# Two-layer transformer kernel: score matmuls without a reader in the last two groups of each attention

### What does this kernel compute?

```python
attn = jnp.einsum('bhqd,bhkd->bhqk', q, k) * scale      # layer 0; layer 1 normalises q and k first
attn = jax.nn.softmax(attn, axis=-1)
out = jnp.einsum('bhqk,bhkd->bhqd', attn, v)
...
x = x + ga * _L0_attn_ref(h, ...)       # then the experts, then attention of layer 1, then local attention
```

### What was edited?

In groups 6 and 7 of each attention TensorE issues, ahead of every `score_minus_max`, one more matmul of the shape of `score_for_max`: its operands are those of `score_for_max` of the same group and place, its result goes into bank 0 (k = 0, 1) or bank 1 (k = 2, 3). No engine reads it and it raises no semaphore. Ahead of the first one TensorE waits until VectorE has read the last score for a maximum. That is 32 matmuls in each attention, 256 in the four turns.

```diff
+                        def score_unread(n, t, k):
+
+                            if (n, t, k) == (NU - 2, 0, 0):
+                                pe.wait_ge(a_mx, a_count(l, NU, 0))
+                            mm(bank[k // 2][:, :], *score_operands(n, t * GRP + k), start=True, stop=True)
+
...
                                 for k in range(GRP):
                                     if n + 2 < NU and k < 2:
                                         score_for_max(n + 2, t * GRP + k)
+                                    if n + 2 >= NU:
+                                        score_unread(n, t, k)
                                     score_minus_max(n, t, k)
                                     if n + 2 < NU and k >= 2:
                                         score_for_max(n + 2, t * GRP + k)
```

### What did one profiled run look like?

The page is one execution under the profiler, slowest core; times in us unless marked ns, Lnnn a source line. Parts: engine busy times, 40 slices in busy tenths (PEclk is TensorE's granted clock), DMA queues, the critical chain, the costliest instruction groups (busy, mean ns, idle before and its releaser), DMA issues. The chain is left out here.

```text
span 3209.0 us, 37205 instructions
## 1 busy us (share of the span) xinstructions
PE 2613.6 (81%) x12382; PEld 1126.9 (35%) x12382; DVE 1806.1 (56%) x3953; ACT 1655.5 (52%) x3650; POOL 406.1 (13%) x379
## 2 busy tenths in 40 slices
PE   2789988777688998777868899878787899887777
PEld 1224322445322432253522342235452233224444
DVE  2753575655493358556458236764737624657463
ACT  0452256766364326676626433666753632467574
POOL 0101101221000100213001110030301011003120
PEclk9789988898797998889869899899987889889998
DMA  4200110000110011000011020100002001000000
GB/s 167 59 26 24 51 36 6 1 1 4 52 41 21 24 51 41 1 1 1 4 52 41 24 65 7 41 1 1 1 7 78 20 31 55 25 17 1 1 1 30
DMA packets 67480, 88.86 MB, mean 28 GB/s; under 512 B 10848, under 2 KB 45664, under 8 KB 66848
## 3 DMA queue, kind: packets, MB, share of 16 engines
q1 hardware_dynamic: 67280, 86.36, 8.7%
HBM read 56.57 MB, written 28.97 MB: 27 GB/s over the span
## 5 line engine op out<-in xcount | busy, mean ns | idle before, releaser
L1101 ACT ACTIVATE stage_memory<-banks 128x512 f32<-128x512 f32 x1024 | 543.9, 600 | 412.3 <-PE banks L801 409.1
L1397 DVE TENSOR_REDUCE mx<-banks 128x1 f32<-128x512 f32 x896 | 559.7, 682 | 129.3 <-PE banks L788 127.1
L801 PE MATMUL banks<-stage_memory 51*128 51x512 bf16 x1024 | 357.1, 443 | 48.7 <-ACT stage_memory L1101 42.5
L817 PE MATMUL banks<-stage_memory 128*16 128x512 f32 x2048 | 323.5, 710 | 75.0 <-ACT stage_memory L1115 74.5
L788 PE MATMUL banks<-stage_memory 48*128 48x512 bf16 x896 | 340.2, 462 | 37.8 <-DVE mx L1397 17.3
L1123 ACT ACTIVATE stage_memory<-banks 128x512 f32<-128x512 f32 (+1 forms) x216 | 128.1, 595 | 420.6 <-PE banks L873 420.1
L1438 DVE TENSOR_TENSOR stage_memory<-stage_memory,banks 128x512 f32<-128x512 f32 (+1 forms) x216 | 147.4, 685 | 327.4 <-PE banks L880 321.5
L1564 POOL TENSOR_TENSOR rs<-ve,mhalf 128x4 f32<-128x4 f32 x49 | 49.3, 1007 | 1720.2 <-DVE ve L1265 1720.2
L1194 ACT ACTIVATE stage_memory<-banks,lm,nrm 128x192 f32<-128x192 f32 (+1 forms) x512 | 248.9, 513 | 0.2
L861 PE MATMUL banks<-stage_memory,mw 128*128 128x512 f32 (+1 forms) x432 | 228.6, 611 | 18.1 <-DVE stage_memory L1438 18.1
L873 PE MATMUL banks<-H,mw 128*128 128x512 f32 (+1 forms) x432 | 228.8, 611 | 3.1 <-issue 3.1
(11 more groups left out here) (193 smaller groups left out, 4198.9 us busy)
## 6 DMA issues: line engine op xcount, KB each, us to landing
stage_memory<-scr_parts SPq DMA_DIRECT2D x256, 96.0 KB, 2.6
stage_memory<-scr_comb SPq DMA_DIRECT2D x64, 256.0 KB, 3.6
scr_parts<-stage_memory SPq DMA_DIRECT2D x34, 384.0 KB, 2.6
scr_parts<-stage_memory SPq DMA_DIRECT2D x34, 256.0 KB, 2.9
mw<-in_moe_w SPq DMA_DIRECT2D x1, 4900.0 KB, 20.9
scr_parts<-stage_memory SPq DMA_DIRECT2D x34, 128.0 KB, 2.8
fw<-in_ffn_w SPq DMA_DIRECT2D x1, 3114.0 KB, 27.1
stage_memory<-m SPq DMA_DIRECT2D x192, 4.0 KB
```

What stands on the lines that cost most here:

```text
L801: mm(bank[(3, 4, 6)[v % 3]][:, :], kst[rows_k, n, pair, t * 128:(t + 1) * 128], qst[rows_k, n, pair, :], start=True, stop=True).then_inc(s ...
L817: r = mm(bank[5][32 * hh:32 * hh + 16, :], vaug[u][:, t, GRP * g + hh, :], pt[(v + k) % PTB], start=(t == 0), stop=(t == NT - 1))
L1101: fn(pt[v % PTB], bank[(3, 4, 6)[v % 3]][:, :], ACT.Exp, scale=float(DH) ** -0.5) \
L1397: nc.vector.tensor_reduce(mx[n % 2][:, c:c + 1], bank[i % 3][:, :], axis=AX.X, op=ALU.max).then_inc(a_mx, 1)
```

### How long did it take before?

| | us |
|---|---|
| median of 3 runs | 3224.49 |
| lowest and highest run | 3206.31, 3236.93 |
| profiled execution, its own time | 3210.82 |
| profiled execution, span | 3209.0 |
| TensorE matmul busy | 2613.6 (81%) |
| VectorE busy | 1806.1 (56%) |
| ScalarE busy | 1655.5 (52%) |
| mean granted TensorE clock | 0.885 of full speed |

### What was predicted before the run?

In the tails ScalarE's 0.6 us exponentials and its hand-over with TensorE were taken to set the pace. 3224 us + 12 (matmuls and wait) - 20 (clock) = 3216 us, between 3190 and 3250.

### What happened to the run time?

Run time went down by 0.6%.

The changed kernel took 3205.31 us (median of 15 runs, 3196.59 to 3212.20) against 3224.72 us before (15 runs, 3206.31 to 3236.93): ratio 0.994, 95% interval 0.9922 to 0.9958, so about 19 us less. Ratios and the means further down leave out two executions that counted as slow, one of 24 of the kernel before and one of the twelve with narrow matmuls. The profiled execution had a span of 3200.1 us at a mean granted clock of 0.892, against 3209.0 us at 0.885. The profiled execution of the kernel before was one of its faster ones (3210.82 us, 14 under the median), so this pair shows only half of the 19 us.

What follows compares the result with a forecast made beforehand.

Steps and rivals of the forecast that it cites:

- clock won in the first attention's tails: Groups 6 and 7, first attention: unread matmuls hold or regain the clock in part, 5 us off each tail, 20 us.
- matmuls that cost 0.5 us a group: Groups 6 and 7 of both attentions: unread matmuls at full clock add 0.5 us a group, 1 us a tail.
- the new wait at 0.5 us a time: Ahead of each of the eight tails: TensorE's wait on the last maximum adds 0.5 us.
- a denser stretch at 0.83: Before a tail: a stretch denser in TensorE work was granted 0.83, against first-attention tails at 0.75 and 0.60.
- The way to the slower side that the prediction named: Eight tails: clock falls anyway, extra columns paid at half speed, about 6 us net each, 3272 us; over 1% slower 0.10.

### Why the prediction held, and which of its terms were off

The main cause of the outcome is the clock: with the unread matmuls, groups 6 and 7 of the first attention (its tails, one in each of the four turns) spent 32 us at 1.2 GHz in the profiled execution where they had spent 95, and became 25.1 us shorter (145.3 to 120.2 us over the four turns). Over all runs the kernel went from 3224.72 to 3205.31 us, ratio 0.994 (0.9922 to 0.9958), with a mean granted clock of 0.8907, against 0.878 in another set of runs of the kernel before. The same wait without the matmuls made it slower (3243 us, ratio 1.0047). Of the 24 profiled tails that had full-width matmuls without a reader beside the score matmuls, none was granted less than 0.78; of the 24 tails without any, 12 got 0.60 or less.

- The prediction was 3216 us, no change over 1%, from three terms: clock won in the first attention's tails (-20 us), matmuls that cost 0.5 us a group (8 us in all), and the new wait at 0.5 us a time (4 us). The time fell inside its range of 3190 to 3250, and the direction was right; the gain was 19 us where 8 were forecast.
- Where the clock would be won, in the first attention's tails: right. With the matmuls in the first attention alone the kernel took 3201 us (ratio 0.9929), with those in the second alone 3221 us (0.9996). The prediction gave as a sign a denser stretch at 0.83; that one lies before a tail of the second attention. The stretches before the first attention's tails had 0.90 to 0.95, which would have been the better support.
- How much: too small. About 87 us less half clock in an execution, at an estimated 0.37 us each, are worth some 32 us over the whole kernel, not 20. The prediction gave each of the four tails 5 us; in the profiled pair they won 4.9, 6.5, 5.1 and 8.6 us. What it did not look at was how long a fall lasts. One of the tails at 0.60 ran nearly all of 983 to 1014 us at half clock; with the change the fall behind VectorE's routing steps, for which TensorE waits, still came (the tail there got 0.78), yet the clock was back within 10 us, and from group 7's first exponential on the four tails had 3 to 4 us of half clock left in place of 55.
- What the matmuls cost: the step that failed. The prediction put it at 0.5 us a group, from groups that also carry maxima, 12.0 against 11.5 us. With unread matmuls a group at full clock took 11.5 us (1293.48 to 1305.00), and four kernels, the one before, those with full and with 64-column matmuls and the one with the wait alone, all took 26.3 us for a second-attention tail at 0.94. They are free since each runs beside a score matmul in the other half of the array's rows: with both on the same half, about 47 us came on top. The 0.5 us belonged to other work of those groups, most likely to VectorE's maxima, which kept it busy for 11.24 of 12.04 us; no run separates that.
- What the wait costs: the size was off the other way. TensorE stopped 9.2 us in eight waits, up to 1.4 us each, against 4 us forecast, and with the wait alone the kernel took 3243 us, ratio 1.0047, an estimated 11 us of it beside the clock. The two errors cancelled by luck: 12 us forecast for matmuls and wait together, about 12 found.
- The way to the slower side that the prediction named (extra columns paid at half speed, 3272 us) did not happen, and for a reason it didn't see: the pairs begin together at half clock too (207.91 us, each 0.6 us long). With operands from the same half as the score matmul, so that the two run in turn, the kernel took 3269 us, ratio 1.015.
- Ruled out: that the stop or the moved phase makes the gain. The wait alone was slower, and with the wait already met and 28 matmuls in place of 32 the gain was all there (3195 us, 0.9925).
- Left open: what in the matmuls holds the clock. With 64 columns in place of 512 the ratio was 0.9972 (0.9941 to 1.0002), between the wait alone and full width; the runs' means put it some 11 us behind full width, which overlapping intervals of the ratios leave unsure. With full width on the same half the clock was no better than before (0.8797), though TensorE was busy for 258 of 291 us in the tails.

The Trainium skill, TensorE: Matmul & The Clock Gate, section What's actually happening, says that the slow clock is the default and that activity releases it. The runs agree in that 256 matmuls with the same wait raised the mean clock from 0.8762 to 0.8907. They also hold a case in which more matmul time came without more clock: with both matmuls on the same half TensorE was busy for 258 of 291 us in the tails and the mean clock was 0.8797, with them on the other half for 193 of 228.5 us and it was 0.8907. Part of the 258 us is itself made by half clock.

### What carries over to other kernels?

Where TensorE waits for another engine and the granted clock of the stretch is well under 1.0, matmuls that nobody reads can pay, if they run beside the needed ones in free rows of the array, as they did here, and no new wait stands in front of them; check the granted clock and the length of the same stretch before and after, not the busy share. Put them only where rows show half clock: the second attention, at 0.82 to 0.94 already, won nothing in time. Time the added wait by itself: here it cost an estimated third of what the clock gave.

### What was not expected of the hardware?

- The clock can stay at half for long though TensorE is far from idle. This window of the kernel before has it busy for 26.26 of 31 us, at a mean clock of 0.50:

```profile
983.00:1014.00 31.00, 26.26 (x96) 4.40 (x92) 3.88 (x18) 14.32 (x27) 0.54 (x1) 0.50 0.12 35
```

- A stop of at most 1.4 us in front of a tail went with half clock in most of it: with the wait alone three of the second attention's four tails got 0.60 and took 34.5 us, 8.2 us more than the fourth at 0.94. The stop isn't needed for such a fall: with unread matmuls in the first attention only, a second-attention tail without any stop got 0.58 and took 35.0 us. That the stop brings it on isn't shown.
- Two 512-column matmuls on the two halves of the rows began at the same hundredth of a us (202.60), on the same half 0.22 us apart (2150.19 and 2150.41); each lasted 0.38 or 0.39 us, as matmuls of this form do at full clock.
- A us at half clock lengthens this kernel by 0.35 to 0.40 us in the sets of ten runs or more, not by half a us; a likely reason is that TensorE's work is only part of the path. From one tail before at 0.60 and one changed at 0.94 it is (38.1 - 29.4) / (30.5 - 3.5) = 0.32 us.
